# A gather moved in part from GpSimd to TensorE, with its products ahead of the counting

## The chip, the cores and the metric

The kernel runs on one core of one Trainium2 chip. The metric is the device time of one execution in microseconds (us). Before the change three runs took 7746.34 to 7756.6 us, with a median of 7753.62 us. A core has five engines that run side by side and wait for each other through semaphores: TensorE (PE, its weight loads PEld), VectorE (DVE), ScalarE (ACT), GpSimd (POOL) and SyncE (SP).

## The reference, cut to what matters

Two layers of a graph network are computed over 12500 nodes of 16 numbers and 412500 edges, sorted by destination. The first layer does this twice:

```python
w = relu(edgefeats @ fnet_w1 + fnet_b1) @ fnet_w2 + fnet_b2
W = w.reshape(-1, nc, nc)
for _ in range(NREPEATS):                  # 2
    xj = hx[edge_src]                      # gather of 412500 rows
    m = jnp.einsum('ei,eio->eo', xj, W)
    agg = segment_sum(m, edge_dst, n_nodes) * inv_deg[:, None]
    hx = _gru_cell(agg, hx, ...)
```

The second layer gathers rows twice and sums them:

```python
msg = jnp.take(x, col, axis=0)
tmp = jnp.take(msg, col, axis=0)
out = jax.ops.segment_sum(tmp, row, num_segments=x.shape[0])
```

Each layer is followed by a sum with its input and a layer normalization.

## The kernel before, in words

The edges are cut into tiles of 128, eight tiles make an octet (403 of them), sixteen octets make a block (26 blocks, 0 to 25). The first layer runs over all octets twice: **pass 0** and **pass 1**. The second layer is reduced to a product with a table of counts, and that table is counted during pass 0, one block behind the first layer's work: in octet q the counting is that of octet q-16.

In every octet of pass 0:

- GpSimd gathers the source rows into `xg`, a ring of eight octets, by eight indirect DMAs of one tile each (`gather`, L881). Once a block it issues one more (`kslots`, L841).
- TensorE turns the edge features (L1005), computes the hidden layer (`hidden`, L1019), forms the octet's sums (`edge_sums`, L1035 and L1039) and counts with eight products of 401 columns (`count_octet`, L990). Where the octet's place in its block, modulo 8, is 1 it also sums a window (`window_sums`, L1077 and L1081), and where it is 3 it merges one (`window_merge`, L1095 and L1099). Both stand in odd octets.
- ScalarE copies the turned features (`ef_out`, L1259), applies the ReLU (`relu`, L1268), makes eight tiles of signs for the counting (`sign_octet`, L1248), and copies the octet's sums out of PSUM (`sums_out`, L1307 and L1308).
- VectorE makes the one-hot tiles of the counting (`hots`, L1626), spreads the gathered rows (`spread_rows`, L1688), places slot numbers for the next octet (`place_hots`, L1675) and takes the counts out of PSUM (`counts_out`, L1640, L1641, L1646).

In pass 1 nothing of the hidden layer is computed again, and there is counting in two blocks only. There, in blocks 2 to 24, GpSimd gathers six of eight tiles. The last two tiles of each octet are **selected on TensorE**, in groups of two octets (a pair: an even octet and the odd one behind it): the source numbers are loaded, spread over all partitions, by SP (`src_load`, L620); VectorE cuts them into bits (`cut_bits`, L1715 and L1716) and writes nine of thirteen one-hot tiles (`node_hots`, L1726); ScalarE writes the other four by an Abs and a ReLU each (`act_hots`, L1293 and L1298); TensorE multiplies them with the node table, held as three bf16 parts, in 13 x 3 = 39 products of 512 columns (`row_sums`, L1056); VectorE masks the result (`mask_rows`, L1733); TensorE folds it (`row_folds`, L1066); ScalarE places the rows into `xg` (`place_rows`, L1279).

No scheduler sets an order here. Every engine runs its own list, written out by hand in `block_of` of that engine, and `hold` waits until a semaphore has reached a value. Two counting products in a row use PSUM banks 4 and 5 in turn, and two groups of selected rows in a row use banks 2 and 3 in turn.

## Time and profile before

| | us |
|---|---|
| median of three runs | 7753.62 |
| the profiled execution | 7747.38 |
| its span, first to last instruction | 7745.6 |
| PE busy | 5717.6 |
| DVE busy | 3740.8 |
| ACT busy | 3259.5 |
| POOL busy | 5621.4 |

The profile is of one execution. Its span is what the instructions of the program cover; the execution's own time lies 1.8 us above it, and 6.2 us below the median of the runs. Busy time is the union of an engine's instructions. Engines run side by side, so the busy times do not add up to the span. The granted clock is the share of TensorE's full clock: 1.0 is 2.4 GHz and 0.5 is 1.2 GHz, and in between is a mean over a stretch that had both.

### The profile page before, as it was taken

To read this page: it belongs to the slowest core of one execution; us is meant where nothing else is said; L and a number is where in the kernel's file an instruction comes from. 1 tells how busy PE (TensorE), PEld (TensorE's weight loads), DVE (VectorE), ACT (ScalarE), POOL (GpSimd) and SP (SyncE) were. 2 spreads that over 40 slices of the span, in tenths; PEclk is the share of its full clock that TensorE was granted. 3 is DMA by queue.
4 is the path that set the end of the run, shared out by engine and by line. 5 is a ranking of instruction groups with operands and counts; after the bars stand their busy time and mean duration, and the time that the engine had idled before them with its cause. 6 is when DMAs were issued, how large, how long until landed. Compare 5 with 4: busy or idle time off the path is not lost.

```text
span 7745.6 us, 166222 instructions
## 1 busy us (share of the span) xinstructions
PE 5717.6 (74%) x46247; PEld 3719.4 (48%) x46247; DVE 3740.8 (48%) x10287; ACT 3259.5 (42%) x7565; POOL 5621.4 (73%) x5778
## 2 busy tenths in 40 slices
PE   2566666666666666666665469999999999999975
PEld 1444444444444444444444245555555555555555
DVE  2444444444444444444444435555555555555533
ACT  0455555555555555455553423333333333333321
POOL 5777777777777777777773777777777777777760
PEclk9666565666665666666666668988889888899875
DMA  5222222222222222222221212222222222222221
GB/s 57 32 38 38 38 36 38 38 38 36 38 37 39 36 37 38 37 37 38 37 38 29 45 34 43 44 43 42 45 42 44 43 43 42 43 42 45 42 53 41
DMA packets 1078668, 310.94 MB, mean 40 GB/s; under 512 B 821596, under 2 KB 1076180, under 8 KB 1076689
## 3 DMA queue, kind: packets, MB, share of 16 engines
q1 hardware_dynamic: 893991, 252.31, 16.5%
q0 software_dynamic: 183744, 47.27, 8.5%
q8 instruction: 455, 7.45, 0.4%
q14 instruction: 478, 3.92, 0.2%
HBM read 193.74 MB, written 105.78 MB: 39 GB/s over the span
## 4 chain that ended last, share of the span: by engine, by line
POOL 48%; PE 22%; issue 18%; DVE 6%; DMA 2%; SPq 1%; DVEq 1%; ACT 0%; POOLq 0%; ACTq 0%
POOL xg L881 48%; PE bank L990 5%; PE bank L1056 5%; PE bank L1081 3%; PE bank L1039 2%; DVE arena L1688 2%; DVE hot_phi L1626 2%; PE bank L1095 1%; PE bank L1197 1%; PE bank L1035 1%; DVE fresh L1641 1%; PE bank L1066 1%; DMA xg<-in_x,src_c 1%; DMA arena<-agg 0%; DMA hist<-zeros 0%
## 5 line engine op out<-in xcount | busy, mean ns | idle before, releaser
L881 POOL DMA_INDIRECT xg<-in_x,src_c x3224 | 3085.6, 957 | 1001.3 <-issue 974.0
L881 POOL DMA_INDIRECT xg<-hx_tab,src_c x2488 | 2495.6, 1003 | 830.4 <-issue 752.7
L1056 PE MATMUL bank<-arena 128*128 128x512 bf16 x7176 | 1771.7, 407 | 2.0 <-DVE arena L1726 1.3
L1248 ACT ACTIVATE arena<-steps_no,bias_c 128x401 bf16<-128x401 f32 x3224 | 1716.3, 620 | 16.2 <-DMA hx_tab<-arena 15.7
L1035 PE MATMUL bank<-slot_hot,xg 128*32 128x8 f32 x12896 | 296.4, 196 | 1769.9 <-DVE arena L1688 1769.1
L1035 PEld LDWEIGHTS bank<-slot_hot,xg 128*32 128x32 f32 x12896 | 234.8, 134 | 2141.9 <-issue 2134.4
L990 PE MATMUL bank<-arena,hot_phi 128*125 128x401 bf16 x3224 | 1242.8, 538 | 9.1 <-ACT arena L1248 6.9
L1688 DVE TENSOR_TENSOR arena<-bank,xg 128x1024 f32<-128x1024 f32 x806 | 981.0, 1217 | 536.4 <-DMA xg<-hx_tab,src_c 364.4
L1056 PEld LDWEIGHTS bank<-arena 128*128 128x128 bf16 x7176 | 731.3, 106 | 931.9 <-issue 264.1
L1307 ACT COPY x_sb<-bank 128x16 f32<-128x16 f32 x806 | 136.4, 169 | 2266.8 <-PE bank L1039 2265.2
L1640 DVE TENSOR_TENSOR h_most<-h_most,hwin 125x400 bf16<-125x400 bf16 x403 | 148.7, 369 | 1857.9 <-PE bank L990 1857.9
L990 PEld LDWEIGHTS bank<-arena,hot_phi 128*125 128x125 bf16 x3224 | 651.5, 213 | 534.4 <-issue 334.3
L1039 PE MATMUL bank<-arena,h_sb 128*32 128x128 f32 x12896 | 740.4, 363 | 3.7 <-issue 3.6
L1081 PE MATMUL bank<-w2x,arena 128*128 128x64 f32 x3264 | 728.9, 401 | 0.0
L1081 PEld LDWEIGHTS bank<-w2x,arena 128*128 128x128 f32 x3264 | 718.0, 311 | 0.0
L1726 DVE TENSOR_SCALAR arena<-arena,node_no 128x512 bf16<-128x512 int32 x1656 | 708.4, 491 | 6.5
L1259 ACT COPY eft<-bank 104x128 f32<-104x128 f32 x403 | 106.9, 265 | 1407.6 <-PE bank L1005 1407.1
L1626 DVE TENSOR_SCALAR hot_phi<-cols,phi_c 128x125 bf16<-128x125 f32 x3224 | 668.7, 297 | 26.4 <-issue 26.4
L1293 ACT ACTIVATE arena<-arena,away_no 128x512 bf16<-128x512 int32 x736 | 492.4, 720 | 36.5 <-issue 30.1
L1039 PEld LDWEIGHTS bank<-arena,h_sb 128*32 128x32 f32 x12896 | 457.3, 146 | 9.4 <-issue 5.5
L1298 ACT ACTIVATE arena<-arena 128x512 bf16<-128x512 bf16 x736 | 418.4, 618 | 0.0
L1019 PE MATMUL bank<-w1x,eft 105*128 105x256 f32 x806 | 378.6, 567 | 23.7 <-ACT h_sb L1268 23.3
(201 smaller groups left out, 4375.1 us busy)
## 6 DMA issues: line engine op xcount, KB each, us to landing
xg<-in_x,src_c POOLq DMA_INDIRECT x3224
h_tab<-h_sb SPq DMA_DIRECT2D x403, 128.0 KB
h_sb<-h_tab SPq DMA_DIRECT2D x403, 128.0 KB
arena<-in_src SPq DMA_DIRECT2D x184, 256.0 KB
xg<-hx_tab,src_c POOLq DMA_INDIRECT x2488
hist<-hwin SPq DMA_DIRECT2D x403, 97.7 KB
ef_sb<-in_edge_attr SPq DMA_DIRECT2D x100, 208.0 KB
arena<-hist SPq DMA_DIRECT2D x4, 2539.1 KB
```

The lines of the kernel that those rows point to most:

```text
L881: pool.indirect_dma_start(out=xg[:, o % RING, k, 0:NC], out_offset=None, in_=rows_of, in_offset=bass.IndirectOffsetOnAxis(ap=src_c[:, par, ...
L990: mm = pe.matmul(bank[4 + o % 2][0:NP_, 0:NV + 1], hot_phi[:, o % 2, k, 0:NP_], signs[:, o % 2, k, 0:NV + 1], start=(k == 0), stop=(k == O ...
L1035: pe.matmul(bank[o % 2][XW * j:XW * (j + 1), col:col + NS], xg[:, o % RING, k, :], slot_hot[:, par, OT * o + k, :], start=True, stop=True, ...
L1039: mm = pe.matmul(bank[o % 2][HID * j:HID * (j + 1), P * g:P * (g + 1)], h_sb[:, o % HR, k, :], xo[:, o % 2, k, :], start=True, stop=True, ...
L1056: mm = pe.matmul(bank[2 + par][:, 0:GE], xt[:, k, g, :], node_hot[:, g, :], start=(g == 0 and k == 0), stop=(g == XG - 1 and k == PARTS - 1))
L1081: mm = pe.matmul(to[:, :, NC + 1:], sums[:, i::NC], w2x[:, i, :], start=(i == 0), stop=(i == NC - 1))
L1248: act.activation(signs[:, o % 2, k, 0:NV + 1], steps_no[:, :], ACT.Sign, bias=bias_c[:, par, OT * o + k:OT * o + k + 1]).then_inc(act_sign ...
L1293: act.activation(apart[:, k, :], low_bits[:, :], ACT.Abs, bias=away_no[:, g:g + 1]).then_inc(hot_apart, 1)
L1298: act.activation(node_hot[:, g, :], apart[:, k, :], ACT.Relu, bias=1.0, scale=-1.0).then_inc(act_hot_done, 1)
L1626: ins = dve.tensor_scalar(hot_phi[:, o % 2, k, 0:NP_], cols3[:, 0:NP_], phi_c[:, par, OT * o + k:OT * o + k + 1], None, ALU.is_equal)
L1688: dve.tensor_tensor(xo[:, o % 2, :, :].rearrange("p k (n i) -> p k n i", n=NS), hots_at(o).unsqueeze(3).to_broadcast([P, OT, NS, NC]), xg[ ...
L1726: ins = dve.tensor_scalar(node_hot[:, g, :], low_bits[:, :], node_no[:, g:g + 1], None, ALU.is_equal).then_inc(node_hot_done, 1)
```

## The change

In pass 0, in blocks 2 to 24, one tile of each octet is now selected on TensorE, as two were (and are) in pass 1. `TP` becomes `TPS = (1, 2)`, by pass: a group of pass 0 has 256 columns instead of 512. Its parts stand like this, for the group of the even octet G:

- SP loads the source numbers in octet G-6.
- VectorE cuts bits and writes all nine of its one-hot tiles in octet G-4, ScalarE its four tiles in octet G-4.
- TensorE multiplies all 39 products in octet G-3, an odd one, ahead of that octet's counting; VectorE masks in G-2; TensorE folds at the end of octet G-2; ScalarE places the rows in octet G-1, behind that octet's signs.
- All groups of pass 0 use the one PSUM bank 5, so the counting keeps to bank 4 alone. The products of a group wait until the rows of the group before are placed (`rows_placed, n + 2`), where pass 1 waits for the placing two groups back (`n + 1`).

Two orders are turned round. In pass 0 ScalarE makes the signs first in an octet, ahead of `ef_out` and `relu`. On VectorE `spread_rows` comes first, then the counts of the octet before, then `place_hots`, then `hots`; before it was `hots`, `spread_rows`, `place_hots` and the counts of this octet.

The core of the diff:

```diff
-TP = 2
-GE = 2 * TP * P
+TPS = (1, 2)
+GES = [2 * tp * P for tp in TPS]
...
-            return OT - TP if r == 1 and not (isinstance(b, int) and not B0 <= b <= B1) else OT
+            return OT if isinstance(b, int) and not B0 <= b <= B1 else OT - TPS[r]
...
+        def rows_bank(r, par):
+
+            return bank[2 + par] if r == 1 else bank[5]
...
-                hold(pe, hwin_out, q + 1)
+                hold(pe, hwin_out, q + 2)
...
+                        if part == 0:
+                            hold(pe, rows_placed, n + (1 if r == 1 else 2))
+                            if first_group(n, r):
+                                hold(pe, xt_split, PARTS * (r + 1))
...
+                        if r == 0 and o % 2 == 1:
+                            row_sums(group_of(r, b, o, 3), (o + 3) // 2 % 2, (0, 1))
                         if counts(r, b) and (r == 0 or o < octets_in(counted_block(r, b))):
                             count_octet(counted_block(r, b) * OPB + o, o)
...
+                        if r == 0 and o % 2 == 0:
+                            row_folds(group_of(r, b, o, 2), (o + 2) // 2 % 2)
...
+                        if counts(r, b) and (r == 0 or o < octets_in(counted_block(r, b))):
+                            sign_octet(counted_block(r, b), o, 1 - par if r == 0 else par)
+                        if r == 0 and o % 2 == 1:
+                            place_rows(b, o, 1)
                         if r == 0:
                             if not (known and q + 2 >= HOCT):
                                 ef_out(q + 2, o)
...
+                        if r == 0 and o % 2 == 0:
+                            act_hots(b, o, 4, (0, 1))
...
+                        if r == 0 and o % 2 == 0:
+                            cut_bits(b, o, 4)
+                            node_hots(b, o, 4, (0, 1))
+                            mask_rows(b, o, 2)
```

TensorE in one odd octet of pass 0, from the octet's sums (L1035 and L1039 before, L1061 after) to its counting (L990 before, L1012 after). Before:

```order
L1035 MATMUL bank<-slot_hot,xg 32x8 [waits h_done,s_copied,xo_done]
L1035 MATMUL bank<-slot_hot,xg 32x8 x7
L1039 MATMUL bank<-arena,h_sb 32x128 x8
L990 MATMUL bank<-arena,hot_phi 125x401 [waits phi_hot,hwin_out,act_signed]
L990 MATMUL bank<-arena,hot_phi 125x401 [waits act_signed] x7
```

And after, where L1078 is `row_sums`:

```order
L1061 MATMUL bank<-arena,h_sb 32x128 x8
L111 ISA
L111 ISA [waits node_hot_done]
L1078 MATMUL bank<-arena 128x256 [waits act_hot_done,rows_placed]
L1078 MATMUL bank<-arena 128x256 x20
L111 REGISTER_ALU
L111 REGISTER_ALU [waits node_hot_done]
L1078 MATMUL bank<-arena 128x256 [waits act_hot_done]
L1078 MATMUL bank<-arena 128x256 x17
L111 REGISTER_ALU [waits phi_hot]
L111 ISA [waits hwin_out]
L1012 MATMUL bank<-arena,hot_phi 125x401 [waits act_signed]
```

39 products of 256 columns stand between the sums and the counting, and the first of them waits for `rows_placed`.

ScalarE in pass 0, from the copying out of an even octet's sums (L1307 and L1308 before) through the next octet. Before, with L1248 the signs:

```order
L1307 COPY x_sb<-bank 128x16 [waits octet_summed]
L1308 COPY arena<-bank 128x256
L1259 COPY eft<-bank 104x128 [waits ef_turned,h_summed]
L1268 ACTIVATE h_sb<-bank 128x256 [waits h_summed,octet_summed,h_kept3]
L1248 ACTIVATE arena<-steps_no,bias_c 128x401 [waits octet_counted]
L1248 ACTIVATE arena<-steps_no,bias_c 128x401 x7
```

And after, from the second half of `act_hots` on (L1325 and L1329), where L1275 are the signs and L1306 is `place_rows`:

```order
L1325 ACTIVATE arena<-arena,away_no 128x256 [waits node_hot_used,act_hot_done]
L1325 ACTIVATE arena<-arena,away_no 128x256
L111 REGISTER_ALU
L1329 ACTIVATE arena<-arena 128x256 [waits hot_apart]
L111 REGISTER_ALU
L1329 ACTIVATE arena<-arena 128x256 [waits hot_apart]
L1275 ACTIVATE arena<-steps_no,bias_c 128x401 [waits octet_counted]
L1275 ACTIVATE arena<-steps_no,bias_c 128x401 x7
L1306 COPY xg<-bank 128x2x16 [waits rows_folded,octet_summed]
L1286 COPY eft<-bank 104x128 [waits ef_turned,h_summed]
L1295 ACTIVATE h_sb<-bank 128x256 [waits h_summed,octet_summed,h_kept2]
```

The placing of rows stands behind eight activations of `act_hots` and eight signs; the signs now come ahead of L1286 and L1295, the old L1259 and L1268.

## Rows read from the trace of the kernel before

**Rows 1.** The page: the span, and the chain that ended last, by line.

```profile
span 7745.6 us, 166222 instructions
...
POOL xg L881 48%; PE bank L990 5%; PE bank L1056 5%; PE bank L1081 3%; PE bank L1039 2%; DVE arena L1688 2%; DVE hot_phi L1626 2%; PE bank L1095 1%; PE bank L1197 1%; PE bank L1035 1%; DVE fresh L1641 1%; PE bank L1066 1%; DMA xg<-in_x,src_c 1%; DMA arena<-agg 0%; DMA hist<-zeros 0%
```

**Rows 2.** Stretches of both passes: window, PE, PEld, DVE, ACT, POOL, clock, DMA, GB/s.

```profile
2000.00:2200.00 200.00, 126.19 (x999) 84.91 (x998) 99.21 (x320) 108.19 (x253) 151.53 (x160) 0.64 0.29 39
5000.00:5200.00 200.00, 187.90 (x1593) 113.08 (x1594) 106.81 (x240) 71.97 (x165) 153.69 (x153) 0.87 0.21 41
```

**Rows 3.** Groups by line, 1000 to 3800 us: busy us, mean ns | idle.

```profile
L881 POOL DMA_INDIRECT xg<-in_x,src_c x2202 | 2108.5, 958 | 671.2 <-issue 666.0 <-PE bank L1039 5.2
...
L1268 ACT ACTIVATE h_sb<-bank 128x256 f32<-128x256 f32 x276 | 105.7, 383 | 159.8 <-PE bank L1019 159.5 <-issue 0.3
```

**Rows 4.** Waits, 1000 to 3800 us: total us, times, longest.

```profile
PE bank L1035 <- DVE arena L1688: 906.6, 227, 7.3
...
DVE bank L1675 <- ACT rel_c L1223: 46.9, 17, 2.8
```

**Rows 5.** Timeline, pass 0, counting of one octet: start us, length us.

```profile
2008.19 2.22 PE L990 MATMUL bank<-arena,hot_phi 128*125 128x401 bf16 x8
...
2010.59 0.37 DVE L1640 TENSOR_TENSOR h_most<-h_most,hwin 125x400 bf16<-125x400 bf16 x1 [1.17 <-PE bank L990]
...
2011.44 4.26 ACT L1248 ACTIVATE arena<-steps_no,bias_c 128x401 bf16<-128x401 f32 x8
...
2012.03 1.68 DVE L1626 TENSOR_SCALAR hot_phi<-cols,phi_c 128x125 bf16<-128x125 f32 x8
...
2014.76 0.21 DVE L1675 COPY bank<-slot_hot 128x64 f32<-128x64 f32 x1
```

**Rows 6.** Timeline of PE, pass 0, counting and a window's sums.

```profile
2046.01 2.94 PE L990 MATMUL bank<-arena,hot_phi 128*125 128x401 bf16 x8
...
2056.01 0.42 PE L1005 MATMUL bank<-ident,ef_sb 128*104 128x128 f32 x1
```

**Rows 7.** Timeline of PE, pass 0, a merge and the next octet.

```profile
2071.36 0.97 PE L1095 MATMUL bank<-a_sb,arena 128*128 128x33 f32 x8
...
2074.82 0.43 PE L1005 MATMUL bank<-ident,ef_sb 128*104 128x128 f32 x1
...
2077.36 2.12 PE L990 MATMUL bank<-arena,hot_phi 128*125 128x401 bf16 x4
```

**Rows 8.** Timeline, pass 1, one pair with selected rows.

```profile
5022.07 0.62 PE L1039 MATMUL bank<-arena,h_sb 128*32 128x128 f32 x16
...
5022.62 4.71 PE L1056 MATMUL bank<-arena 128*128 128x512 bf16 x21
...
5023.14 1.34 ACT L1293 ACTIVATE arena<-arena,away_no 128x512 bf16<-128x512 int32 x2
...
5024.38 1.14 ACT L1298 ACTIVATE arena<-arena 128x512 bf16<-128x512 bf16 x2
...
5027.79 0.43 DVE L1715 TENSOR_SCALAR arena<-arena 128x512 int32<-128x512 int32 x1 [3.88 <-PE bank L1056]
...
5028.73 2.07 DVE L1726 TENSOR_SCALAR arena<-arena,node_no 128x512 bf16<-128x512 int32 x5
5028.88 4.04 PE L1056 MATMUL bank<-arena 128*128 128x512 bf16 x18
5029.17 0.21 ACT L1279 COPY xg<-bank 128x64 f32<-128x64 f32 x1 [0.55 <-PE bank L1066]
```

**Rows 9.** Timeline of PE, pass 1: products behind a wait.

```profile
5045.98 6.44 PE L1056 MATMUL bank<-arena 128*128 128x512 bf16 x18
...
5112.94 6.04 PE L1056 MATMUL bank<-arena 128*128 128x512 bf16 x21
```

**Rows 10.** Stretches inside these products, columns as in rows 2.

```profile
5023.00:5033.00 10.00, 10.00 (x96) 4.99 (x97) 5.02 (x10) 5.56 (x12) 7.56 (x9) 1.00 0.26 52
...
5046.00:5051.00 5.00, 5.00 (x14) 1.79 (x15) 1.19 (x2) 2.59 (x5) 3.78 (x5) 0.51 0.25 66
```

More of the change, by code:

```diff
@@ L646, in block_of @@
                         q = b * OPB + o
-                        n = group_of(r, b, o, 10)
-                        if n is not None and o % 2 == 0:
-                            src_load(b, o, n)
+                        if o % 2 == 0:
+                            src_load(r, b, o, 6 if r == 0 else 10)
+                        if r == 0 and isinstance(b, int) and (b, o) == (1, 0):
+                            hold(sp, xt_zero, 1)
+                            rows_load(x)
                         if r == 1 and isinstance(b, int) and (b, o) == (HB - 2, 13):
                             hold(sp, hwin_stored, 16 * (HOCT + 2))
-                            hold(sp, rows_placed, NGROUPS + 2)
+                            hold(sp, rows_placed, NGROUPS * REPEATS + 2)
                             h_rows(0)
@@ L1064, in row_folds @@
                     hold(pe, rows_masked, n + 3)
-                    for k in range(2 * TP):
-                        mm = pe.matmul(bank[2 + par][:, NC * k:NC * (k + 1)], own_rows[:, P * k:P * (k + 1)], fold[:, :],
-                                       start=True, stop=True)
+                    for k in range(2 * TPS[r]):
+                        mm = pe.matmul(rows_bank(r, par)[:, NC * k:NC * (k + 1)], own_rows[:, P * k:P * (k + 1)],
+                                       fold[:, :], start=True, stop=True)
                     mm.then_inc(rows_folded, 1)
@@ L1704, in split_rows, with cut_bits @@
                         dve.tensor_tensor(rest, rest, part, ALU.subtract).then_inc(xt_rest, 1)
[L1706 to L1709 removed]
+                def cut_bits(b, o, ahead):
+                    n, par = group_of(r, b, o, ahead), (o + ahead) // 2 % 2
+                    if n is None:
+                        return
+                    hold(dve, src_all_in[par], 16 * (half_of(r, b, o, ahead) + 1))
@@ L1729, in mask_rows, with node_hots @@
-                def mask_rows(n, par):
+                def node_hots(b, o, ahead, parts):
+                    n, par = group_of(r, b, o, ahead), (o + ahead) // 2 % 2
+                    if n is None:
+                        return
+                    for part in parts:
+                        if r == 1:
+                            hold(dve, node_hot_used, XG * n + (HALF if part == 0 else XG))
+                        elif not first_group(n, 0):
+                            hold(dve, node_hot_used, XG * n)
+                        for g in DGS[part]:
+                            dve.tensor_scalar(node_hot[:, g, hot_cols(r, par)], low_bits[:, 0:GES[r]], node_no[:, g:g + 1],
+                                              None, ALU.is_equal).then_inc(node_hot_done, 1)
@@ L1772, in block_of @@
                         cpar = 1 - par if r == 0 else par
+                        spread_rows(b, o)
+                        before = (b, o - 1) if o else (b - 1, OPB - 1)
+                        if not (known and b == 0 and o == 0) and counts(r, before[0]) and (
+                                r == 0 or before[1] < octets_in(counted_block(r, before[0]))):
+                            counts_out(counted_block(r, before[0]) * OPB + before[1], before[1])
+                        if not (last and o == LB_O - 1):
+                            place_hots(b + (o + 1) // OPB, (o + 1) % OPB, par if o < OPB - 1 else 1 - par)
                         if counting:
```

209 lines of the change are left out of this document (103 added, 106 removed).

## The prediction

> **What bounds the kernel now.** I read the page first, then stretches of both passes, then the groups by line and the waits of pass 0, and last the timeline of single octets. The chain that ended last gives GpSimd's gathers 48% and nothing else more than 5% [rows 1], which is an average over two passes, so each has to be read by itself. In 200 us of pass 0 GpSimd issues 160 DMAs while TensorE is busy for 126 us, VectorE for 99 and ScalarE for 108 [rows 2]. Between 1000 and 3800 us GpSimd waits for TensorE 5.2 us in all; the rest of its idle time, 666.0 us, is the gap of issuing, which comes with every gather [rows 3]. TensorE in that stretch waits 906.6 us for the spread rows [rows 4]: it follows GpSimd. So pass 0 is bound by the number of gathers. There are 276 octets in 2800 us [rows 3], or 10.14 us each, 20.3 us for a pair, **162.3 us for a block** of sixteen. A block has 16 x 8 + 1 = 129 issues (the one is `kslots`), 1.258 us each. In pass 1 the same 200 us hold 153 issues and 188 us of TensorE at a clock of 0.87 [rows 2]: there both are nearly full, and the change leaves that pass as it is.
>
> **What GpSimd gains.** In blocks 2 to 24, 23 of them, a block keeps 16 x 7 + 1 = 113 issues, 142.2 us. If nothing else were late, a block would lose 20.1 us. What is late next decides, and that is a loop through three engines.
>
> **The loop.** The 39 products of a group wait for the placing of the group before (`rows_placed, n + 2`). The group before is placed in the same odd octet, by ScalarE, and ScalarE reaches that only behind eight activations of `act_hots` of the even octet and eight signs. `act_hots` in turn needs the even octet's sums copied out, thus `edge_sums` of the even octet, and the bits that VectorE cuts behind `counts_out` of the odd octet before. Both of these stand behind TensorE's previous odd octet: its 39 products, its counting and its window work. So nearly all is in series: TensorE's odd octet, then VectorE or the even octet's sums, then ScalarE, then TensorE's next odd octet. Only the even octet's counting and the fold lie beside it. I count a pair from the end of an odd octet's counting to the end of the next.
>
> In four of eight pairs of a block no window work follows the counting. Then the way through VectorE is the later one:
> - from the last product to the counts 0.18 us, the counts until the next operation 1.44 (2010.59 to 2012.03), `place_hots` 0.21, `hots` 1.68 [rows 5].
> - cutting the bits: 0.94 us for 512 columns (5027.79 to 5028.73) [rows 8]. For 256 it lies between half, 0.47, and 0.94; I take 0.55, with 0.3 for four holds and the semaphore to ScalarE. Sum: 4.36.
> - `act_hots`: four activations of 512 columns take 1.34 + 1.14 = 2.48 us [rows 8]. Eight of 256 columns lie between 2.48 and 4.96. An activation of 256 columns takes 383 ns by itself [rows 3], some 0.3 to 0.37 in a row; eight of these, with a wait for the first half's ReLU, make 3.0.
> - the eight signs 4.26 [rows 5], 4.2 up to the next operation. Placing 0.21 [rows 8], with 0.2 of holds and semaphores: 0.41.
> - the 39 products. At full clock (1.00, so 2.4 GHz [rows 10]) 21 products of 512 columns take 4.71 us [rows 8], 0.22 each, so 39 of half the width take 4.3. But here they come behind a wait. In pass 1 such a burst of 18 took 6.44 us where 18 in an unbroken stretch took 4.04, and one of 21 took 6.04 for 4.71 [rows 8, 9]; the clock granted in the first of them was 0.51, so 1.2 GHz [rows 10]. That is 2.40 and 1.33 us more, 1.9 in the mean. I take 4.3 + 1.9 = 6.2. All of it at half clock would be 8.6: eight counting products of 401 columns took 2.94 us [rows 6], 0.34 each without the tail, which is 0.22 for 256 columns.
> - the counting right behind, warm: 8 x 0.22 x 401/512 = 1.4, with its end 1.55.
>
> Together 4.36 + 3.0 + 4.2 + 0.41 + 6.2 + 1.55 = **19.7 us**.
>
> In two pairs `window_sums` follows, 7.1 us (2048.95 to 2056.01) [rows 6]. It also delays the next octet's sums, and these are then the later way: features, hidden layer and sums take 2.54 us (2074.82 to 2077.36) [rows 7], and from the last sum to the first Abs 0.45 us (5022.69 to 5023.14) [rows 8]. 7.1 + 2.54 + 0.45 + 3.0 + 4.2 + 0.41 + 6.2 + 1.55 = **25.5 us**. In two pairs it is `window_merge`, 3.4 us (2071.36 to 2074.82) [rows 7]; the features and sums behind it find the clock at either level, so between half of 2.54 and all, 1.9. That gives **21.1 us**. Once a block VectorE also waits for the turned edges ahead of `place_hots`, now on this loop: 46.9 us over 17 times is 2.8 each [rows 4], of which I count half, 1.4, as part lies in front of the wait.
>
> A block: 4 x 19.7 + 2 x 25.5 + 2 x 21.1 + 1.4 = 173.4 us, against 162.3 before. So 11.0 us more, times 23 = 253 us. With the profiled execution's 7747 that makes **8000 us**; the median lies 6 us above the profiled one, so 8005.
>
> **What costs nothing, and under which cover.** VectorE's nine one-hot tiles (2.07 us for five of 512 columns [rows 8], so some 2.6 for nine of 256) and the mask come to an end about 7.6 us after the counting; the fold, some 1 us, and the next sums, 2.5, end by 11.1, ahead of the placing at 12.0. That is 0.9 us of cover; beyond it each us is one in half of the pairs. SP's loads of source numbers are issued two octets ahead. One PSUM bank for the counting adds a wait for `counts_out` of the octet before; it is over 1.8 us after that octet's counting, by when the sums of the next have just ended. The counts stored to HBM leave an octet later and nobody waits. ScalarE's other work is in the waits of the loop.
>
> **A page's rule at the clock.** Rows 9 and 10 show products behind a wait at 1.2 GHz and slower by 1.3 to 2.4 us a burst. By the Trainium skill, "TensorE: Matmul & The Clock Gate", section "What's actually happening", the array is throttled by default and its own activity releases it. By that rule a burst placed directly behind a wait pays for the warm-up on its widest work, where the counting ahead of it would have paid for some; the trace agrees with it. Without the warm-up it is the third case below.
>
> **The rivals.**
> - *GpSimd still bounds.* If my loop is wrong, and the placing runs ahead, a block takes 142.2 us, and the time is 7747 - 20.1 x 23 = 7285. But pass 1, with VectorE writing one-hot tiles beside the gathers, has 153 issues where pass 0 has 160 [rows 2], 1.307 us each; so 147.7 a block and 7411. I take 7350. For it: GpSimd waits for nothing now. Against it: the waits are in the code, and their sum is longer by 26 us a block. By the Trainium skill, "GPSIMD Engine Reference", section "1. Specifications", GpSimd shares its SBUF interfaces with VectorE and the two contend in certain modes of VectorE; by that the upper of these two holds, and the two steps in rows 2 agree.
> - *The loop bounds, but the clock stays up.* Then the products take 4.3 us: 8 x 1.9 = 15.2 us less, 158.2 a block, 4.1 less than before, so 7650: faster. For it: in pass 1 the clock is 0.87 [rows 2]. Against it: in each pair of the loop TensorE waits for ScalarE just ahead of the products, for 1 to 3 us. From 1.4 us less a pair the loop is the shorter one, so it decides at this term.
> - *The clock never rises in the burst.* Products at 8.6 us: 19.2 more a block, 8440. Both bursts of rows 9 rose before their end, against it.
> - *The change doesn't do what it says.* GpSimd's list has seven gathers an octet in blocks 2 to 24, so that is out.
>
> **How the numbers follow.** The loop with mixed clock 0.66, GpSimd as bound 0.15, the loop with a warm clock 0.14, all at half clock 0.05. The forecast's own range: `act_hots` from -0.5 to +2.0 us a pair, the cold start by 0.6 either way, the cut bits +0.4 in half the pairs; times 184 pairs, -200 and, as not all is at its dear end, +200: 7800 to 8200. The range given reaches down to the warm clock and leaves GpSimd's bound and the cold case out, 0.2: 7640 to 8210. What a measurement of this kernel can tell from no change is 0.2%, some 15 us. Faster by more: 0.15 + 0.12 of the warm case + 0.02 of the cheap end, 0.29. Within: 0.05. Slower: 0.66.
>
> **What would show it.** In 200 us of pass 0 fewer octets than now: a pair of 21.7 us in place of 20.3. GpSimd waits for TensorE (`edge_sums`, a slot of the ring) for some 25 us and more a block, where it now waits for nothing. TensorE's longest wait is ahead of the first of the 39 products, for ScalarE's placing, with the signs just before it. These products take 6 us, the first at 1.2 GHz. The forecast is wrong if GpSimd's gathers still follow each other at 1.26 us with no wait, if the wait ahead of the products names VectorE's mask or the fold, or if the products take 4.3 us in most pairs.

## The result and the profile after

The changed kernel takes 7970.3 us in the median of 4 runs (7966.6 to 7973.0); the kernel before, on the same chip, 7754.4 (4 runs). The ratio is 1.028, with a 95% interval of 1.0262 to 1.0298: slower by 216 us. The forecast was 8005.

The page of the kernel after, its span, the busy time of the engines and the chain by line (L903 is the gather that was L881, L1078 the products of pass 0 and of pass 1, L1012 the counting, L1275 the signs):

```profile
span 7968.9 us, 193968 instructions
...
PE 6318.4 (79%) x53791; PEld 4391.7 (55%) x54159; DVE 4358.9 (55%) x12500; ACT 3780.2 (47%) x9221; POOL 5318.2 (67%) x5410
...
POOL xg L903 30%; PE bank L1078 17%; ACT arena L1275 5%; PE bank L1104 5%; PE bank L1012 5%; PE bank L1061 2%; DVE arena L1771 2%; DVE hot_phi L1664 1%; PE bank L1089 1%; PE bank L1118 1%; PE bank L1224 1%; PE bank L1041 1%; PE bank L1057 1%; DVE arena L1726 1%; DVE fresh L1679 1%
```

GpSimd's share of the chain falls from 48% [rows 1] to 30%. The products are at 17%, and in the chain of 1000 to 3800 us alone they lead with 29.8%, where no line of GpSimd is among the first ten. Three stretches of pass 0 follow, columns as in rows 2; the second and the third lie inside one burst of products, which begins at 2016.72, at a clock of 1.00 up to 2017.5:

```profile
2000.00:2200.00 200.00, 160.76 (x1386) 121.47 (x1384) 118.22 (x393) 121.42 (x306) 126.87 (x131) 0.77 0.28 40
2017.00:2020.00 3.00, 3.00 (x19) 2.16 (x18) 1.12 (x1) 3.00 (x9) 2.09 (x4) 0.59 0.12 18
2021.00:2023.00 2.00, 2.00 (x20) 1.76 (x18) 0.00 (x0) 0.51 (x1) 1.45 (x2) 1.00 0.06 7
```

GpSimd issues 131 DMAs in 200 us where it issued 160 [rows 2]. A block holds 113 of them instead of 129, so blocks of the same length as before would have had 160 x 113 / 129 = 140 in that time. Here is where GpSimd's time goes, from the groups by line between 1000 and 3800 us (busy us, mean ns, then idle time and what ended it):

```profile
L903 POOL DMA_INDIRECT xg<-in_x,src_c x1818 | 1755.3, 966 | 1026.1 <-issue 593.1 <-PE bank L1061 433.0
```

It waits 433.0 us for TensorE's sums, where it waited 5.2 [rows 3]. The stretch holds 2800 / 172.2 = 16.3 blocks (the 172.2 us is worked out below), so these are 26.6 us a block. The waits of the same stretch (total us, times, longest), with the places that the prediction spoke of:

```profile
PE bank L1078 <- ACT xg L1306: 272.3, 126, 4.2
PE bank L1089 <- DVE arena L1781: 199.4, 57, 4.2
PE bank L1057 <- DVE arena L1726: 27.0, 41, 1.0
DVE arena L1726 <- issue: 24.3, 8, 3.2
ACT arena L1275 <- issue: 16.4, 8, 2.2
PE bank L1027 <- issue: 15.1, 8, 2.4
DVE bank L1713 <- ACT rel_c L1250: 8.3, 16, 0.7
```

TensorE's wait for the spread rows, 906.6 us before [rows 4], is 27.0. Its largest is now the first product's wait for ScalarE's placing (L1306): 272.3 us, 126 times, so ahead of nearly each group. The second, for VectorE's mask (L1781), is the fold's, and lies beside the loop.

One pair of the loop, from the end of an odd octet's counting to that of the next, with no window work in it but with the octet of the turned edges (timeline: start us, length us, and in brackets the idle time before and what ended it):

```profile
2022.64 1.54 PE L1012 MATMUL bank<-arena,hot_phi 128*125 128x401 bf16 x8
...
2024.35 0.37 DVE L1678 TENSOR_TENSOR h_most<-h_most,hwin 125x400 bf16<-125x400 bf16 x1 [6.24 <-PE bank L1012]
...
2026.50 0.23 DVE L1713 COPY bank<-slot_hot 128x64 f32<-128x64 f32 x1 [0.62 <-ACT rel_c L1250]
...
2028.39 0.29 DVE L1756 TENSOR_SCALAR arena<-arena 128x256 int32<-128x256 int32 x1
...
2029.01 0.91 ACT L1325 ACTIVATE arena<-arena,away_no 128x256 bf16<-128x256 int32 x2 [2.68 <-DVE arena L1756]
...
2032.05 4.25 ACT L1275 ACTIVATE arena<-steps_no,bias_c 128x401 bf16<-128x401 f32 x8
...
2032.20 1.00 PE L1089 MATMUL bank<-fold,arena 128*128 128x16 f32 x4 [4.05 <-DVE arena L1781]
...
2036.20 0.16 ACT L1306 COPY xg<-bank 128x32 f32<-128x32 f32 x1
...
2036.51 6.81 PE L1078 MATMUL bank<-arena 128*128 128x256 bf16 x39 [0.96 <-ACT xg L1306]
...
2037.02 4.29 ACT L1275 ACTIVATE arena<-steps_no,bias_c 128x401 bf16<-128x401 f32 x8
...
2043.16 1.54 PE L1012 MATMUL bank<-arena,hot_phi 128*125 128x401 bf16 x8
```

The counting ends at 2024.18 and the next at 2044.70, 20.5 us later. Each row starts when the one that releases it is done: VectorE's way to the cut bits 4.83 us (2024.18 to 2029.01), `act_hots` 3.04, signs 4.15, placing 0.31, products 6.65, counting 1.54. All of this lies in series; beside it are the fold (2032.20) and the even octet's signs (2037.02). The forecast had 4.36, 3.0, 4.2, 0.41, 6.2 and 1.55 for these. In 182 of the 183 pairs of blocks 2 to 24 the first product starts 0.14 us after the placing is done, and the octet's sums on TensorE ended earlier, by 2.1 us in the mean: the placing is what the products wait for.

A pair with `window_sums` (L1104) in it, by the same view:

```profile
2056.32 5.47 PE L1078 MATMUL bank<-arena 128*128 128x256 bf16 x39 [0.46 <-ACT xg L1306]
...
2061.62 1.54 PE L1012 MATMUL bank<-arena,hot_phi 128*125 128x401 bf16 x8
...
2063.17 7.16 PE L1104 MATMUL bank<-w2x,arena 128*128 128x64 f32 x32
...
2070.13 0.42 PE L1027 MATMUL bank<-ident,ef_sb 128*104 128x128 f32 x1
...
2073.16 0.91 ACT L1325 ACTIVATE arena<-arena,away_no 128x256 bf16<-128x256 int32 x2
2073.43 0.95 POOL L903 DMA_INDIRECT xg<-in_x,src_c  x1 [8.35 <-PE bank L1061]
...
2080.66 1.65 PE L1078 MATMUL bank<-arena 128*128 128x256 bf16 x7 [3.43 <-ACT xg L1306]
```

The view ends at 2082, so its last row has only the first seven of 39 products. From first product to first product it is 24.34 us: products 5.30, counting 1.55, the sums 6.96, features and octet sums with the step to ScalarE 3.03, and 7.50 for `act_hots`, signs and placing. GpSimd stands still for 8.35 us here, behind the sums that wait for the window's work.

To measure the loop over blocks 2 to 24 I took the time from the first product of each group to that of the next, 183 of them, by the octets between which they lie; for the kernel before, the time of its 23 blocks by its gathers:

| pair | forecast us | measured us |
|---|---|---|
| octets 13 to 15 | 19.7 | 19.15 |
| 15 to 1 of the next block | 19.7 | 21.55 |
| 5 to 7 (turned edges) | 19.7 + 1.4 | 19.96 |
| 7 to 9 | 19.7 | 19.76 |
| 1 to 3, 9 to 11 (`window_sums`) | 25.5 each | 24.62, 24.33 |
| 3 to 5, 11 to 13 (`window_merge`) | 21.1 each | 21.45, 21.41 |
| block, after | 173.4 | 172.2 |
| block, before | 162.3 | 162.8 |

172.2 - 162.8 = 9.4 us a block, times 23 = 217 us, which is the whole difference of the runs (216).

### The profile page after: what moved, and what is told of

Same layout as the page of the kernel before. It is cut to its first block, busy times and chain, and to the rows that moved or that the text cites. A ratio compares the mean times of both kernels' runs of the same rounds, so it can differ in the third digit from the quotient of the medians.

```text
span 7968.9 us, 193968 instructions
## 1 busy us (share of the span) xinstructions
PE 6318.4 (79%) x53791; PEld 4391.7 (55%) x54159; DVE 4358.9 (55%) x12500; ACT 3780.2 (47%) x9221; POOL 5318.2 (67%) x5410
## 3 DMA queue, kind: packets, MB, share of 16 engines
q1 hardware_dynamic: 956569, 277.23, 18.3%
## 4 chain that ended last, share of the span: by engine, by line
PE 36%; POOL 31%; issue 16%; ACT 7%; DVE 7%; DMA 1%; DVEq 1%; SPq 1%; ACTq 0%; POOLq 0%
POOL xg L903 30%; PE bank L1078 17%; ACT arena L1275 5%; PE bank L1104 5%; PE bank L1012 5%; PE bank L1061 2%; DVE arena L1771 2%; DVE hot_phi L1664 1%; PE bank L1089 1%; PE bank L1118 1%; PE bank L1224 1%; PE bank L1041 1%; PE bank L1057 1%; DVE arena L1726 1%; DVE fresh L1679 1%
## 5 line engine op out<-in xcount | busy, mean ns | idle before, releaser
L903 POOL DMA_INDIRECT xg<-in_x,src_c x2856 | 2759.5, 966 | 1466.0 <-issue 936.7
L1078 PE MATMUL bank<-arena 128*128 128x256 bf16 (+1 forms) x13984 | 2866.5, 374 | 442.3 <-ACT xg L1306 381.6
L903 POOL DMA_INDIRECT xg<-hx_tab,src_c x2488 | 2517.8, 1012 | 831.6 <-issue 752.1
L1078 PEld LDWEIGHTS bank<-arena 128*128 128x128 bf16 x14352 | 1600.5, 114 | 1650.7 <-issue 724.2
L1275 ACT ACTIVATE arena<-steps_no,bias_c 128x401 bf16<-128x401 f32 x3224 | 1720.5, 626 | 36.1 <-issue 20.5
L1771 DVE TENSOR_SCALAR arena<-arena,node_no 128x256 bf16<-128x256 int32 (+1 forms) x3312 | 1181.0, 426 | 315.5 <-PE bank L1078 262.2
L1325 ACT ACTIVATE arena<-arena,away_no 128x256 bf16<-128x256 int32 (+1 forms) x1472 | 826.2, 610 | 253.8 <-DVE arena L1756 199.4
L1012 PE MATMUL bank<-arena,hot_phi 128*125 128x401 bf16 x3224 | 821.3, 403 | 71.8 <-DVE hwin L1684 71.1
L1104 PE MATMUL bank<-w2x,arena 128*128 128x64 f32 x3264 | 729.7, 395 | 0.0
L1104 PEld LDWEIGHTS bank<-w2x,arena 128*128 128x128 f32 x3264 | 717.2, 310 | 0.0
L1012 PEld LDWEIGHTS bank<-arena,hot_phi 128*125 128x125 bf16 x3224 | 506.9, 163 | 319.9 <-issue 147.1
L1329 ACT ACTIVATE arena<-arena 128x256 bf16<-128x256 bf16 (+1 forms) x1472 | 678.3, 509 | 0.0
L1061 PE MATMUL bank<-arena,h_sb 128*32 128x128 f32 x12896 | 656.8, 333 | 0.0
L1286 ACT COPY eft<-bank 104x128 f32<-104x128 f32 x403 | 105.6, 262 | 1126.8 <-PE bank L1027 1126.3
L1089 PE MATMUL bank<-fold,arena 128*128 128x16 f32 x2208 | 366.3, 294 | 288.7 <-DVE arena L1781 288.7
L1089 PEld LDWEIGHTS bank<-fold,arena 128*128 128x128 f32 x2208 | 358.0, 235 | 357.4 <-issue 349.0
```

Source lines behind the costliest of these rows:

```text
L903: pool.indirect_dma_start(out=xg[:, o % RING, k, 0:NC], out_offset=None, in_=rows_of, in_offset=bass.IndirectOffsetOnAxis(ap=src_c[:, par, ...
L1012: mm = pe.matmul(bank[4][0:NP_, 0:NV + 1], hot_phi[:, o % 2, k, 0:NP_], signs[:, o % 2, k, 0:NV + 1], start=(k == 0), stop=(k == OT - 1))
L1061: mm = pe.matmul(bank[o % 2][HID * j:HID * (j + 1), P * g:P * (g + 1)], h_sb[:, o % HR, k, :], xo[:, o % 2, k, :], start=True, stop=True, ...
L1078: mm = pe.matmul(rows_bank(r, par)[:, 0:GES[r]], xt[:, k, g, :], node_hot[:, g, hot_cols(r, par)], start=(g == 0 and k == 0), stop=(g == X ...
L1089: mm = pe.matmul(rows_bank(r, par)[:, NC * k:NC * (k + 1)], own_rows[:, P * k:P * (k + 1)], fold[:, :], start=True, stop=True)
L1104: mm = pe.matmul(to[:, :, NC + 1:], sums[:, i::NC], w2x[:, i, :], start=(i == 0), stop=(i == NC - 1))
```

## The experiments

All kernels are built from the changed one, and each diff is against it. "After" stands for the changed kernel, 7970.3 us. "A group" is 39 products; its length is the busy time of L1078 between 1000 and 3600 us by the number of products over 39. Rows of that view read: busy us, mean ns, then idle time and what ended it. In the kernel after it is 777.0 / 121 = 6.42 us:

```profile
L1078 PE MATMUL bank<-arena 128*128 128x256 bf16 x4719 | 777.0, 344 | 256.1 <-ACT xg L1306 255.6
```

**Counting first again.** The 39 products go back behind the odd octet's counting; all else stays.

```diff
-                        if r == 0 and o % 2 == 1:
-                            row_sums(group_of(r, b, o, 3), (o + 3) // 2 % 2, (0, 1))
                         if counts(r, b) and (r == 0 or o < octets_in(counted_block(r, b))):
                             count_octet(counted_block(r, b) * OPB + o, o)
+                        if r == 0 and o % 2 == 1:
+                            row_sums(group_of(r, b, o, 3), (o + 3) // 2 % 2, (0, 1))
```

> In odd octets of pass 0 the counting stands ahead of the 39 products again, all else as in the changed kernel. Loop theory (products wait for ScalarE's placing, which stands behind eight activations and eight signs; the counting then follows in series): the eight counting products, 1.5 us, move into the wait ahead of the products (2.1 us a pair in the changed kernel), the counts reach VectorE some 6 us earlier, and the products find TensorE's clock higher more often, 5.2 us in place of 6.2. A pair takes about 18.3 us in place of 21.5, close to GpSimd's 17.8: 7400 to 7500 us. Rival, TensorE's own work bounds pass 0: the same products in another order, 7970 us within 20. Rival, the way over VectorE's mask and the fold bounds: that way begins at the counts, which now lie beside the products, so about 19.5 us a pair, 7600.

Measured: 7508.2 us (7504.7 to 7516.3), ratio to the kernel before 0.9681 [0.9665, 0.9697]. Its groups by line:

```profile
L903 POOL DMA_INDIRECT xg<-in_x,src_c x1920 | 1851.0, 964 | 727.8 <-issue 587.6 <-PE bank L1061 140.2
...
L1078 PE MATMUL bank<-arena 128*128 128x256 bf16 x5317 | 698.1, 298 | 14.9 <-issue 14.3
```

That is just above the 7400 to 7500 expected. The group is 5.12 us long instead of 6.42 and waits for nothing; a pair is 19.05 us, where 18.3 was expected and the kernel after has 21.53. So the order of products and counting costs 462 us: with the one tile on TensorE and the turned orders, but the counting first, the kernel is 3.2% faster than before. 1.30 of the 2.48 us a pair are the products' length. I read the other 1.2 as most of the counting's 1.55, which now lies in the wait for the placing instead of behind the products.

**Two activations more on the loop.** ScalarE makes two more signs of 401 columns into memory that nobody reads, behind `act_hots`, in even octets.

```diff
+                            act.activation(spare_a[:, 0, 0:NV + 1], steps_no[:, :], ACT.Sign)
+                            act.activation(spare_a[:, 1, 0:NV + 1], steps_no[:, :], ACT.Sign)
```

> The changed kernel with two more activations of 401 columns on ScalarE in each even octet of pass 0, behind act_hots and ahead of the next octet's signs; their output is not used. Two such take 1.05 us (eight signs take 4.26). Loop theory: all of it lies on the loop, 184 pairs and some 20 more outside the blocks with selected rows, 1.05 x 184 = 193 us more than the changed kernel: 8160. Rival, TensorE's own work or VectorE's mask and fold bound: 8000 at most, as ScalarE is busy for 47% of the time.

**The same two beside the loop.** They stand behind `place_rows`, in odd octets.

> The changed kernel with the same two activations, but in each odd octet of pass 0 behind the placing of rows, where the loop has already gone over to TensorE. Loop theory: they lie beside the 39 products (6.2 us) and cost nothing: 7970 within 20. Rival, ScalarE's total of work counts, wherever it stands: as much as with the two activations in even octets, 8160.

Measured: 8115.3 us (8114.2 to 8119.2) with the two on the loop, ratio 1.0463 [1.0446, 1.0481]; 7963.5 us (7962.6 to 7964.3) with the two beside it, ratio 1.0266 [1.0249, 1.0283]. The products of the first, then of the second:

```profile
L1079 PE MATMUL bank<-arena 128*128 128x256 bf16 x4524 | 736.9, 342 | 390.5 <-ACT xg L1307 390.5
```

```profile
L1079 PE MATMUL bank<-arena 128*128 128x256 bf16 x4719 | 771.7, 343 | 262.1 <-ACT xg L1307 262.1
```

The same work on the same engine costs 145 us at one place and nothing at the other: ScalarE is not full, it is the place between `act_hots` and the placing that counts. The wait ahead of the products grows from 2.1 to 3.4 us a group (390.5 / 116). I had expected all of the 1.05 us in each pair, 193 us; 0.83 came (22.36 us a pair for 21.53). Most of what is missing is the size of the two activations: from the first Abs to the placing it is 8.07 us in the mean where it was 7.20, thus 0.87 more and not 1.05. The products change by place, but hardly in the mean: the groups at octets 15 and 7 are 0.8 us shorter behind the longer wait, those at octets 1 and 9 are 0.6 and 0.8 us longer, and the mean of all is 0.07 shorter.

**Placing first.** ScalarE places the rows of the group ahead of the odd octet's signs, so the signs leave the loop.

```diff
-                        if counts(r, b) and (r == 0 or o < octets_in(counted_block(r, b))):
-                            sign_octet(counted_block(r, b), o, 1 - par if r == 0 else par)
                         if r == 0 and o % 2 == 1:
                             place_rows(b, o, 1)
+                        if counts(r, b) and (r == 0 or o < octets_in(counted_block(r, b))):
+                            sign_octet(counted_block(r, b), o, 1 - par if r == 0 else par)
```

> In odd octets of pass 0 ScalarE places the rows ahead of the octet's signs, all else as in the changed kernel. Loop theory: the signs, 4.2 us, leave the loop. The products then begin when the even octet's counting, the fold and the odd octet's sums are done. After a window that is 3 to 4 us earlier, in pairs without one 0.9 (there the mask and the fold are next): 2.2 us a pair in the mean, and up to 0.5 more where a shorter wait leaves the clock up: 7490 to 7570 us. Rival, TensorE's own work bounds: 7970. Rival, mask and fold bound already: 7970 less 0.9 in four of eight pairs at most, 7890.

Measured: 7357.2 us (7343.2 to 7366.3), ratio 0.9483 [0.9467, 0.9498]: 5.2% faster than the kernel before, and the fastest kernel of this study. Its groups by line:

```profile
L903 POOL DMA_INDIRECT xg<-in_x,src_c x2027 | 1956.9, 965 | 619.8 <-issue 608.4 <-PE bank L1061 11.4
...
L1078 PE MATMUL bank<-arena 128*128 128x256 bf16 x5577 | 715.2, 294 | 11.1 <-ACT xg L1306 10.2 <-issue 0.2
```

And its timeline around one placing:

```profile
2006.55 0.59 PE L1089 MATMUL bank<-fold,arena 128*128 128x16 f32 x4 [3.43 <-DVE arena L1781]
2007.29 0.18 ACT L1306 COPY xg<-bank 128x32 f32<-128x32 f32 x1 [0.81 <-PE bank L1089]
2007.44 4.27 ACT L1275 ACTIVATE arena<-steps_no,bias_c 128x401 bf16<-128x401 f32 x8
2009.52 4.95 PE L1078 MATMUL bank<-arena 128*128 128x256 bf16 x39
```

A stretch of 200 us of it, columns as in rows 2:

```profile
2000.00:2200.00 200.00, 166.27 (x1551) 128.94 (x1541) 145.24 (x473) 141.93 (x358) 152.15 (x158) 0.83 0.36 48
```

The placing is done at 2007.47, two us ahead of the products, and the signs run beside them. The 39 products wait for nothing, and a group is 5.00 us long. A pair takes 18.25 us, a block 146.0.

GpSimd's waits are gone (11.4 us in 2600), and yet it is not the bound. By its row an issue takes (1956.9 + 608.4) / 2027 = 1.266 us, so 143 us for the 113 of a block (143.7 from one `kslots` to the next), and TensorE's block is longer than that. So GpSimd runs ahead in the ring: at the head of block 2 VectorE spreads an octet's rows 4 us after their gathers have ended, at the head of block 22 it does so 51 us after; in the kernel before it was 1.5 to 7.5 us throughout. In the chain of 1000 to 3600 us the products lead with 24.7%, and no line of GpSimd is among the first ten. What bounds is TensorE's own list, with its wait at the fold, which lay beside the loop in the kernel after (1000 to 3600 us: total us, times, longest):

```profile
PE bank L1089 <- DVE arena L1781: 271.5, 86, 6.2
```

I had expected 7490 to 7570 from a loop still a little longer than GpSimd's gathers. It is a little longer, but shorter than I had worked out: the wait ahead of the products goes to zero, and the group is 1.4 us shorter, where I had allowed for up to 0.5.

The time lies beside that of the prediction's rival in which GpSimd still bounds, 7350 us, and that is chance. With GpSimd as the bound at 143.7 us a block the time would be 7747 - (162.3 - 143.7) x 23 = 7319 us. By the Trainium skill, "GPSIMD Engine Reference", section "1. Specifications", GpSimd and VectorE share SBUF interfaces and contend in certain modes of VectorE. VectorE is busy for 145 us of 200 here and was for 99 in the kernel before [rows 2], and an issue takes 1.266 us where it took (2108.5 + 666.0) / 2202 = 1.260 [rows 3]: this pair of kernels shows almost nothing of it. The 1.307 us of pass 1, from which that rival had its upper end, do not come back here.

**Both orders.** Counting ahead of the products and placing ahead of the signs, the edits of the first and of the last kernel together.

> Both edits at once in odd octets of pass 0: the counting ahead of the 39 products, and the placing ahead of the signs. Loop theory: with the placing ahead the signs are off the way to the products, and putting the counting, which needs the signs, ahead of the products puts them back on it: about as the kernel with the counting first alone, 7508 us, within 40, so slower than with the placing first alone (7357). Rival, each order saves time of its own on TensorE (a shorter way to the counts, a warmer clock): faster than 7357, by as much as GpSimd's 17.8 us a pair allows, 7300.

Measured: 7522.6 us (7502.1 to 7533.3), ratio 0.9697 [0.9681, 0.9713]. As expected, it is the first kernel's time again (0.9681, the intervals overlap). With the counting first on TensorE the products stand behind the counting, and the counting waits for the signs, so an earlier placing is of no use: inside the counting TensorE waits 143 us of 2600 for the signs. The products ahead of the counting, which cost 462 us by themselves, are the better order once the placing stands ahead of the signs: 165 us better than the counting first.

**ScalarE's order turned back.** Features and ReLU stand ahead of signs and placing again.

```diff
-                        if counts(r, b) and (r == 0 or o < octets_in(counted_block(r, b))):
-                            sign_octet(counted_block(r, b), o, 1 - par if r == 0 else par)
-                        if r == 0 and o % 2 == 1:
-                            place_rows(b, o, 1)
                         if r == 0:
...
+                        if counts(r, b) and (r == 0 or o < octets_in(counted_block(r, b))):
+                            sign_octet(counted_block(r, b), o, 1 - par if r == 0 else par)
+                        if r == 0 and o % 2 == 1:
+                            place_rows(b, o, 1)
```

> The changed kernel with ScalarE's order in pass 0 turned back: turned features and ReLU ahead of the signs, the placing still directly behind the signs. Loop theory: the signs of an odd octet then wait for that octet's hidden layer, which stands behind the fold on TensorE, so the loop takes in the mask or the even counting, the fold and the hidden layer: 2.9 us more in pairs without a window, 1.7 behind window_sums and 0.8 behind a merge, 2.1 in the mean, times 184: 8350. Rival, the turned order of ScalarE is worth nothing: 7970.

Measured: 8687.2 us (8685.3 to 8699.0), ratio 1.1212 [1.1194, 1.1231]. A pair is 25.46 us. ScalarE's timeline in one pair, with the counting ahead of it and the products behind (28 of the 39, as the view ends at 2034):

```profile
2013.44 1.54 PE L1012 MATMUL bank<-arena,hot_phi 128*125 128x401 bf16 x8
2015.23 0.27 ACT L1286 COPY eft<-bank 104x128 f32<-104x128 f32 x1 [8.21 <-PE bank L1027]
2015.73 0.38 ACT L1295 ACTIVATE h_sb<-bank 128x256 f32<-128x256 f32 x1 [0.23 <-PE bank L1041]
2016.01 4.25 ACT L1275 ACTIVATE arena<-steps_no,bias_c 128x401 bf16<-128x401 f32 x8
...
2020.48 0.91 ACT L1325 ACTIVATE arena<-arena,away_no 128x256 bf16<-128x256 int32 x2
...
2025.02 4.26 ACT L1275 ACTIVATE arena<-steps_no,bias_c 128x401 bf16<-128x401 f32 x8
2029.17 0.17 ACT L1306 COPY xg<-bank 128x32 f32<-128x32 f32 x1
2029.49 4.73 PE L1078 MATMUL bank<-arena 128*128 128x256 bf16 x28 [3.87 <-ACT xg L1306]
```

I had expected 8350, with one set of eight signs on the loop as in the kernel after. There are two: the even octet's signs wait for its ReLU, which waits for TensorE behind the odd octet's counting (8.21 us idle), and `act_hots` stands behind these signs. In the kernel after, the even octet's signs are made beside the products (2037.02 in its timeline), and that is what the turned order gives. So this part of the change is worth 717 us, given the rest.

**VectorE's order turned back.** `hots` first, then spread, `place_hots` and this octet's counts, as in the kernel before.

```diff
-                        spread_rows(b, o)
-                        before = (b, o - 1) if o else (b - 1, OPB - 1)
-                        if not (known and b == 0 and o == 0) and counts(r, before[0]) and (
-                                r == 0 or before[1] < octets_in(counted_block(r, before[0]))):
-                            counts_out(counted_block(r, before[0]) * OPB + before[1], before[1])
-                        if not (last and o == LB_O - 1):
-                            place_hots(b + (o + 1) // OPB, (o + 1) % OPB, par if o < OPB - 1 else 1 - par)
...
+                        spread_rows(b, o)
+                        if not (last and o == LB_O - 1):
+                            place_hots(b + (o + 1) // OPB, (o + 1) % OPB, par if o < OPB - 1 else 1 - par)
+                        if counting:
+                            counts_out(cb * OPB + o, o)
```

> The changed kernel with VectorE's order turned back: one-hot tiles of the counting, spread rows, slot numbers, then the counts of this octet, and only then the cut bits. Loop theory: the bits of an even octet are then cut behind that octet's own counting, which lies behind the octet's sums: 4.6 us more a pair behind a window and 6.5 without, 5.5 in the mean, times 184 = 1010: 8800 to 9000. Rival, cutting bits has room in VectorE's idle time (busy 55%): 7970.

Measured: 9067.6 us (9064.8 to 9076.2), ratio 1.1702 [1.1682, 1.1721], just above what was expected; a pair is 27.53 us. The waits between 1000 and 3800 us:

```profile
POOL xg L903 <- PE bank L1061: 917.8, 178, 8.9
...
PE bank L1089 <- DVE arena L1781: 597.2, 102, 6.3
...
PE bank L1057 <- DVE arena L1726: 373.5, 178, 4.2
```

The products no longer wait for the placing (3.2 us in 2600), and still a group is 5.95 us long (559.6 us for 3666 products); the loop now runs through VectorE's mask and the spread rows. So this kernel shows that the turned order is needed beside the rest of the change, worth 1097 us, but it tests another loop than the one in the forecast.

**Idle products in the wait.** Eight products of 240 columns, into columns of a bank that nobody reads, stand in odd octets ahead of the 39 and behind the waits that keep the window's sums apart from them. They lie in the time in which TensorE waits for the placing. Those waits for the window (`a_copied`, `win_out`) come earlier with them; nothing else changes.

```diff
+                    for k in range(8):
+                        pe.matmul(bank[6][:, 272:512], xt[:, 0, 0, :], node_hot[:, 0, 0:240],
+                                  start=True, stop=True)
```

> The changed kernel with eight idle products of 240 columns on TensorE, read by nobody, between an odd octet's sums and the first of the 39 products, thus in the wait for the placing (2.1 us a pair in the mean). At 1.2 GHz they take 1.6 us. Theory that the clock makes a wait cost twice: the 39 products, 6.1 us a pair now, begin warmer and take 0.8 us less; in pairs whose wait is shorter than the idle products (about 1 us in half of them) 0.6 is lost. Net -0.5 us a pair: 7880. Rival, the clock is set by the whole octet and not by the wait: the products stay at 6.1 us and the idle ones cost 0.6 us in half the pairs: 8025.

Measured: 7805.9 us (7805.0 to 7810.3), ratio 1.0072 [1.0056, 1.0089]. Groups by line (L1095 are the idle products, L1323 the placing), and a stretch at the head of one burst of products, that of octet 11 (2015.83), columns as in rows 2:

```profile
L1078 PE MATMUL bank<-arena 128*128 128x256 bf16 x4907 | 638.7, 296 | 167.4 <-ACT xg L1323 167.4
...
L1095 PE MATMUL bank<-arena 128*128 128x240 bf16 x1000 | 171.4, 333 | 0.0
```

```profile
2016.00:2017.00 1.00, 1.00 (x11) 0.90 (x10) 1.00 (x1) 1.00 (x5) 0.88 (x1) 1.00 0.76 73
```

TensorE does 1000 products more in this stretch, and the kernel is 164 us faster than the one after. The group is 638.7 / 125.8 = 5.08 us long instead of 6.42. The columns, the operands and the bank are the same; the clock is what differs. At octet 11, the place of this burst, all 23 groups run at 1.00 from the start to the end, and take 4.14 us from the first product to the last. In the kernel after, all 23 begin at 0.50 there (the one at 2080.66 has 0.50 from 2081 to 2085) and take 6.63. Of all groups 49% begin at the lower of the two levels instead of 79%. I had expected 90 us, from products 0.8 us shorter; they are 1.34 shorter. A pair gained 0.84 us, less than the 1.34 of the products: where TensorE waited under 1 us for the placing (the groups at octets 7, 9 and 15), it now waits for nothing and the idle products, 1.4 us a burst, end last. That they delay the group there follows from these numbers and was not tried by itself. By the Trainium skill, "TensorE: Matmul & The Clock Gate", section "What's actually happening", the array is throttled by default and its own activity releases it; this pair of kernels agrees with it, 6.42 against 5.08 us.

Not tried: two halves of PSUM bank 5 for alternate groups, so that products would wait for the placing of two groups back. TensorE would then write a bank while ScalarE reads it, and no whole bank is free in pass 0.

## Why the prediction came out as it did

- *What bounds.* Pass 0 was bound by GpSimd before, and by the loop after. Both kernels that shorten the loop (placing first, counting first) are faster than the one after, the one that lengthens it is slower, and the same work beside it costs nothing. GpSimd's waits, forecast at some 25 us and more a block, are 26.6.
- *The loop's order.* The timeline runs through the links as they were named: counting, VectorE's cut bits, `act_hots`, signs, placing, products. The longest total wait of TensorE is the named one. In the mean of all 183 pairs `act_hots` and signs take 7.20 us (7.2 forecast), the placing 0.31 (0.41), the counting 1.54 (1.55).
- *Pairs without window work.* 19.7 forecast; 19.15, 19.96 and 19.76 where the loop alone sets them. In the pair of the timeline VectorE's way was 4.83 in place of 4.36, as `place_hots` waited 0.62 us for the turned edges, and the products took 6.65 in place of 6.2.
- *Turned edges: mis-sized.* 1.4 us a block was the forecast. The wait is 8.3 us over 16 times, 0.5 each, and the pair is 0.2 longer than its neighbour.
- *The pair from octet 15 to 1: a term that was missing.* 21.55 us for 19.7. It takes 22.7 to 23.8 us in nearly every second block and some 20.5 in the others. A turn of the program's loop holds two blocks, and eight times in the stretch VectorE, ScalarE and TensorE each stand 1.9 to 3.0 us in the mean on `issue` (24.3, 16.4 and 15.1 us over 8) just behind its jump back. Before, TensorE had the like and GpSimd's gathers hid it; on a loop with nothing beside it, it shows. From the counting to the first Abs these pairs take 5.60 us in the mean in place of 4.36, and some 4.5 where no jump back lies in them. The other term is the burst at octet 15, the longest of the eight places: 6.91 us to the counting in place of 6.2. With the placing 0.1 shorter that makes 1.85 us a block, so the forecast's 1.4 for the edges stood in for something else of nearly its size, and that was luck.
- *`window_sums` pairs: mis-sized by 1.0 each.* 24.5 for 25.5. Their chain in the timeline is the forecast's term by term (6.96 for 7.1, 3.03 for 2.99, 7.50 for 7.61) but for the products, 5.30 in place of 6.2. From first to last start these bursts take 5.2 to 5.5 us in the mean of their positions, the others 5.8 to 6.8.
- *`window_merge` pairs.* 21.4 for 21.1: products 6.7 between first and last start instead of 6.2 in all.
- *The cold start.* 1.9 us over 4.3 was the term, from two bursts of pass 1. On the loop, from the first product to the counting, it is 6.24 us in the mean in place of 6.2 (6.42 is the same with the end of the last product). By place it varies by more than the term allowed for, from 5.3 us (octet 9) to 6.9 (octet 15); the sum came out because dear and cheap places stand against each other, which nothing in the prediction had worked out. What sets a burst's length is the time that it has at the lower level of the clock: from the first product to the last it takes 4.15 us plus 0.49 for each us of it at 0.50, within 0.1 us in all 184 bursts of this kernel and in those of five of the experiments. The mean burst has 4.1 us at 0.50, which is 2.0 us of cost.
- *What costs nothing.* SP's loads, the bank of the counting and the stored counts show in no wait above; VectorE's one-hot tiles and the fold had their cover: the placing came last ahead of the products in 182 of 183 pairs. The cover is thinnest at octet 1 in blocks without the jump back, under 0.5 us in nearly all of them.
- *The sum.* 173.4 forecast and 172.2 measured, on 162.3 forecast and 162.8 measured: 11.0 us a block (11.1 by its own terms) became 9.4. The 35 us between 8005 and 7970 are, a block, 2 x 1.0 us of the sums, less 0.7 of the merges and 0.2 of the rest, which went the other way, and 0.5 in the kernel before.
- *The rivals.* GpSimd as the bound gave 7350; what spoke against it, the waits in the code, decided. Once the signs are off the loop the time is 7357, but there too GpSimd is faster than TensorE, 143.7 us a block against 146.0. The warm clock gave 7650: with idle products the group is as short as 5.08 us, not 4.3, and the time is 7806, so part of that rival's way was open but not all. All at half clock gave 8440: no group is longer than 7.2 us, where 8.6 would be it, and each has some of its time at full clock.

The longest burst, from the chain of the kernel after between 1000 and 3800 us (start us, length us):

```profile
2858.26 7.23 PE bank L1078 x39
```

What stays open: when the clock falls and rises. Behind a wait of 2.40 us in the mean the group at octet 13 starts at full clock 22 times in 23, falls inside the burst, and takes 5.81 us from the first product to the last; at octet 9, behind 0.43 us, it starts at half clock 23 times in 23 and takes 5.18. With VectorE's order turned back the products wait for nothing and a group still takes 5.95 us. So neither the wait just ahead nor the clock at the first product tells the length.

## What to carry to other kernels

When work moves off the engine that bounds onto others, write down the ring of waits that the moved work closes, from one iteration's end to the next, and compare its sum with what the bound engine has left: here 21.5 us a pair against 18.0 (143.7 / 8). Then ask of each link whether it has to be in that ring; here eight signs stood between the inputs and a 0.16 us copy for which 39 products waited, and two lines changed places were worth 613 us. A wait just ahead of a dense burst can cost more than its length, when the burst then runs in part at the lower clock, and in such a ring that part too has nothing beside it. And when an engine stops waiting, compare its own pace with the kernel's before calling it the bound: with the placing first GpSimd waits for nothing, and is still 2 us a block faster than the kernel.

## What the chip showed that was not expected

- Idle work made a kernel faster. Eight products of 240 columns in TensorE's wait, 1.4 us a burst, took 164 us off 7970, by a group of 5.08 us for 6.42. At one place of the block the same burst went from 6.63 to 4.14 us.
- A burst of the same 39 products took from 5.3 to 6.9 us in the mean of its place in the block, and each burst's length follows, within 0.1 us, from how long the clock stood at 0.50 in it.
- The jump back of the program's loop held VectorE, ScalarE and TensorE for 1.9 to 3.0 us each in the mean, once in two blocks. Where a faster engine bounds it is hidden; on a ring of waits it is not.
- Activations of 256 columns in a row step by 0.41 us (Abs from int32) and 0.31 us (ReLU): eight of them took 3.04 us, where four of 512 took 2.48 [rows 8].
